# State-space mixer: recurrence in halves, six of 32 input products of a sequence on GpSimd, normalised rows in place

## What was changed

The recurrence and the exponential of each step are made in two halves of 512 tokens, the second recurrence starting from the last column of the first; on VectorE the next step's product and the work for other sequences stand between the two halves, on ScalarE the work for the next sequence stands between the two exponentials. In steps 2, 5, 8, 11, 14 and 17 of each sequence the input product is made by GpSimd, three steps ahead; its row of B comes by DMA from a copy in DRAM, as the rows of C do, and TensorE doesn't spread it. The normalised rows are written over their input `r`, and `y3` is dropped. Waits are counted accordingly.

```diff
-    XT, PX, HS, HC, CS = 3, 3, 3, 3, 4
+    B_ROWS = slice(8, 8 + 16)
+    XT, PX, HS, HC, CS, BS = 3, 3, 3, 3, 4, 2
+    BY_POOL = (2, 5, 8, 11, 14, 17)
+    # pool_steps(s), dve_steps(s): how many of the steps below s have their product on GpSimd, on VectorE
...
         # sync
             def rows_out(b):
                 sp.wait_ge(row_ok, HALVES * (b + 1))
                 sp.dma_start(c_d[b], crow[ROWS, :]).then_inc(row_out, 16)
+                sp.dma_start(b_d[b], crow[B_ROWS, :]).then_inc(row_out, 16)
...
+            def input_row(j):
+                s = POOL_STEPS[j]
+                b, n = s // STEPS, s % NS
+                sp.wait_ge(row_out, 32 * (b + 1))
+                if j >= BS:
+                    sp.wait_ge(px_pool, j - BS + 1)
+                sp.dma_start(bs[:, j % BS, :], b_d[b, n:n + 1, :].to_broadcast([P, CTX])).then_inc(bs_in[j % BS], 16)
...
         # gpsimd
             def read_out(s):
-                pool.wait_ge(scan_done, s + 1)
+                pool.wait_ge(scan_done, HALVES * (s + 1))
...
+            def inputs(s):
+                b, c, j = s // STEPS, (s % STEPS) // NS, pool_steps(s)
+                pool.wait_ge(bs_in[j % BS], 16 * (j // BS + 1))
+                pool.wait_ge(dtx_ok[c], b + 1)
+                if s >= PX:
+                    pool.wait_ge(scan_done, HALVES * (s - PX + 1))
+                pool.tensor_tensor(px[:, s % PX, :], bs[:, j % BS, :], dtx[:, b % 2, c, :], ALU.mult).then_inc(px_pool, 1)
...
+            inputs(POOL_STEPS[0])
             for b in range(BATCH):
                 for k in range(STEPS):
-                    read_out(STEPS * b + k)
+                    s = STEPS * b + k
+                    if s + PX < TOTAL and is_pool(s + PX):
+                        inputs(s + PX)
+                    read_out(s)
...
         # scalar
-            def step(s):
+            def step(s, half):
...
                 if s:
-                    act.wait_ge(scan_done, s)
-                act.activation(pa[:, :], dt[:, b % 2, c, :], ACT.Exp, scale=av[:, c * NS + n:c * NS + n + 1]).then_inc(a_done, 1)
+                    act.wait_ge(scan_done, HALVES * (s - 1) + half + 1)
+                act.activation(pa[:, half_of(half)], dt[:, b % 2, c, half_of(half)], ACT.Exp,
+                               scale=av[:, c * NS + n:c * NS + n + 1]).then_inc(a_done, 1)
...
-                act.activation(crow[ROWS, half_of(half)], pr[ROWS, half_of(half)], ACT.Copy).then_inc(row_ok, 1)
+                act.activation(crow[0:DK, half_of(half)], pr[0:DK, half_of(half)], ACT.Copy).then_inc(row_ok, 1)
...
                 for k in range(STEPS):
-                    step(STEPS * b + k)
+                    step(STEPS * b + k, 0)
                     if b + 1 < BATCH:
                         ahead(b + 1, k)
+                    step(STEPS * b + k, 1)
...
         # tensor
-                    if s + 2 < TOTAL:
+                    if s + 2 < TOTAL and not is_pool(s + 2):
                         spread_b(s + 2)
...
         # vector
             def residual(b, half):
...
                 if b:
-                    dve.wait_ge(y_ok, b)
+                    dve.wait_ge(z_out, 16 * HALVES * b)
...
             def normed(b):
                 dve.wait_ge(pow_done, b + 1)
-                if b:
-                    dve.wait_ge(z_out, 16 * HALVES * b)
                 for t in range(NT):
-                    m = dve.tensor_scalar(y3[:, t, :], r[:, t, :], mv[:, t, 0:1], rstd[:, t:t + 1], ALU.subtract, ALU.mult)
+                    m = dve.tensor_scalar(r[:, t, :], r[:, t, :], mv[:, t, 0:1], rstd[:, t:t + 1], ALU.subtract, ALU.mult)
...
-            def scan(s):
-                dve.wait_ge(px_done, s + 1)
-                dve.wait_ge(a_done, s + 1)
-                if s >= HS:
-                    dve.wait_ge(hc_done, s - HS + 1)
-                dve.tensor_tensor_scan(hs[:, s % HS, :], pa[:, :], px[:, s % PX, :], 0.0, ALU.mult, ALU.add).then_inc(scan_done, 1)
+            def scan(s, half):
+                cols = half_of(half)
+                dve.wait_ge(a_done, HALVES * s + half + 1)
+                if half == 0:
+                    if is_pool(s):
+                        dve.wait_ge(px_pool, pool_steps(s + 1))
+                    else:
+                        dve.wait_ge(px_done, dve_steps(s + 1))
+                    if s >= HS:
+                        dve.wait_ge(hc_done, s - HS + 1)
+                    carried = 0.0
+                else:
+                    dve.wait_ge(scan_done, HALVES * s + 1)
+                    carried = hs[:, s % HS, BANK - 1:BANK]
+                dve.tensor_tensor_scan(hs[:, s % HS, cols], pa[:, cols], px[:, s % PX, cols], carried, ALU.mult,
+                                       ALU.add).then_inc(scan_done, 1)
...
                     s = STEPS * b + k
-                    if s + 1 < TOTAL:
+                    scan(s, 0)
+                    if s + 1 < TOTAL and not is_pool(s + 1):
                         inputs(s + 1)
...
                     if b + 1 < BATCH:
                         ahead(b + 1, k)
-                    scan(s)
+                    scan(s, 1)
```

More of the change, by code:

```diff
@@ L1055, in state_space, with pool_steps, dve_steps, is_pool @@
     ROWS = slice(2 * 16, 3 * 16)
-    XT, PX, HS, HC, CS = 3, 3, 3, 3, 4
+    B_ROWS = slice(8, 8 + 16)
+    XT, PX, HS, HC, CS, BS = 3, 3, 3, 3, 4, 2
+    BY_POOL = (2, 5, 8, 11, 14, 17)
+    def pool_steps(s):
+        return (s // STEPS) * len(BY_POOL) + sum(k < s % STEPS for k in BY_POOL)
+    def dve_steps(s):
+        return s - pool_steps(s)
+    def is_pool(s):
+        return s % STEPS in BY_POOL
+    POOL_STEPS = [b * STEPS + k for b in range(BATCH) for k in BY_POOL]
     with ExitStack() as ctx:
@@ L1067, in state_space @@
         c_d = nc.dram_tensor("readout_rows", [BATCH, NS, CTX], F32, kind="Internal").ap()
+        b_d = nc.dram_tensor("input_rows", [BATCH, NS, CTX], F32, kind="Internal").ap()
         xt = sb("m_xt", [P, XT, NT, P], F32)
@@ L1093, in state_space @@
         cs = sb("m_cs", [P, CS, CTX], F32)
+        bs = sb("m_bs", [P, BS, CTX], F32)
         hs = sb("m_hs", [P, HS, CTX], F32)
@@ L1097, in state_space @@
         r = sb("m_r", [P, NT, P], F32)
-        y3 = sb("m_y3", [P, NT, P], F32)
         st = sb("m_st", [P, NT, 6], F32)
@@ L1150, in state_space @@
         scan_done = sem("m_scan_done")
+        px_pool = sem("m_px_pool")
+        bs_in = [sem(f"m_bs_in{i}") for i in range(BS)]
         cs_in = [sem(f"m_cs_in{i}") for i in range(CS)]
@@ L1182, in store @@
                 for half in range(HALVES):
-                    sp.dma_start(z_d[HALVES * b + half], y3[:, half * TILES:(half + 1) * TILES, :]).then_inc(z_out, 16)
+                    sp.dma_start(z_d[HALVES * b + half], r[:, half * TILES:(half + 1) * TILES, :]).then_inc(z_out, 16)
             def rows_out(b):
@@ L1187, in rows_out @@
                 sp.dma_start(c_d[b], crow[ROWS, :]).then_inc(row_out, 16)
+                sp.dma_start(b_d[b], crow[B_ROWS, :]).then_inc(row_out, 16)
             def readout(s):
                 b, n = s // STEPS, s % NS
-                sp.wait_ge(row_out, 16 * (b + 1))
+                sp.wait_ge(row_out, 32 * (b + 1))
                 if s >= CS:
@@ L1211, in _ @@
                 readout(s)
+            for j in range(BS):
+                input_row(j)
             for b in range(BATCH):
@@ L1221, in _ @@
                         readout(STEPS * b + k + CS - 1)
+                    if k + 2 in BY_POOL[:-BS]:
+                        input_row(len(BY_POOL) * b + BY_POOL.index(k + 2) + BS)
+                    if k == 18 and b + 1 < BATCH:
+                        for i in range(BS):
+                            input_row(len(BY_POOL) * (b + 1) + i)
             store(BATCH - 1)
@@ L1275, in _ @@
         def _(act):
-            def step(s):
+            def step(s, half):
                 b, c, n = s // STEPS, (s % STEPS) // NS, s % NS
-                if n == 0:
+                if n == 0 and half == 0:
                     act.wait_ge(dtx_ok[c], b + 1)
                 if s:
-                    act.wait_ge(scan_done, s)
-                act.activation(pa[:, :], dt[:, b % 2, c, :], ACT.Exp, scale=av[:, c * NS + n:c * NS + n + 1]).then_inc(a_done, 1)
+                    act.wait_ge(scan_done, HALVES * (s - 1) + half + 1)
+                act.activation(pa[:, half_of(half)], dt[:, b % 2, c, half_of(half)], ACT.Exp,
+                               scale=av[:, c * NS + n:c * NS + n + 1]).then_inc(a_done, 1)
             def tokens_hi(b, half):
@@ L1305, in projected @@
                 if b >= 2:
-                    act.wait_ge(px_done, STEPS * (b - 1))
+                    act.wait_ge(px_done, dve_steps(STEPS * (b - 1)))
                 act.activation(xs[0:DK, b % 2, half_of(half)], pr[0:DK, half_of(half)], ACT.Copy).then_inc(xs_hi, 1)
                 if b:
-                    act.wait_ge(row_out, 16 * b)
```

(24 more changed lines are left out.)

## The program it belongs to

```python
x_conv = silu(conv(x_inner) + conv_b)                 # 256 channels, (d)
x_dbl = x_conv @ x_proj_w.T                           # dt_lr (8), B_ssm (16), C_ssm (16)
dt = softplus(dt_lr @ dt_proj_w.T + dt_proj_b)
A = -exp(A_log)                                       # (d, n), n of 16 states
dA = exp(einsum('bld,dn->bldn', dt, A))
dBx = einsum('bld,bln->bldn', dt * x_conv, B_ssm)
# for every token l:  h = dA * h + dBx ;  y = einsum('bdn,bn->bd', h, C_ssm)
y = y + x_conv * D_param
out = (y * silu(z)) @ out_proj_w.T
x = layernorm(x + out)
```

## Where the time went without the edit

| what | value |
|---|---|
| time, median of three runs | 2180.03 us (2179.75 to 2182.02) |
| the profiled execution's own time | 2179.6 us |
| its span in the profile | 2177.8 us |
| recurrences of the mixer (L1591), first and last start | 1545.8 and 2057.1 us |
| busy shares of the span: TensorE, VectorE, ScalarE, GpSimd | 89%, 64%, 43%, 59% |
| from 1720 to 1760 us: busy VectorE, TensorE, GpSimd, ScalarE, of 40 us | 37.35, 33.98, 24.66, 20.20 us |

### Profiler output for the unedited kernel

One profiled execution on the slowest core, in us unless ns is written; L12 is line 12 of the kernel. 1 busy time (PEld: TensorE's weight loads), 2 busy tenths in 40 slices (PEclk: granted clock), 3 DMA queues, 4 the chain that ended last, 5 costly groups with the idle time before them and its releaser, 6 DMA issues. The chain is left out here.

```text
span 2177.8 us, 32780 instructions
## 1 busy us (share of the span) xinstructions
PE 1940.9 (89%) x11122; PEld 1168.7 (54%) x11122; DVE 1387.3 (64%) x1740; ACT 928.9 (43%) x1128; POOL 1290.7 (59%) x847
## 2 busy tenths in 40 slices
PE   6999999999999999999969999995787878876747
PEld 3555555555555555555547888873443434333347
DVE  5656666666566665665624445442698889899875
ACT  2455454554544545545432222223555463552231
POOL 1777777777777777777742222220569586685552
PEclk9999999999999999999979999996699999999975
DMA  2211011010110110101111121102233433333210
GB/s 91 98 44 44 29 43 46 31 43 34 43 43 29 43 46 32 43 29 48 54 61 44 53 91 48 53 5 99 105 136 128 140 123 135 137 135 135 97 58 30
DMA packets 49427, 148.39 MB, mean 68 GB/s; under 512 B 6176, under 2 KB 7328, under 8 KB 47968
## 3 DMA queue, kind: packets, MB, share of 16 engines
q1 hardware_dynamic: 49376, 147.74, 19.3%
HBM read 124.39 MB, written 23.33 MB: 68 GB/s over the span
## 5 line engine op out<-in xcount | busy, mean ns | idle before, releaser
L315 POOL TENSOR_TENSOR a_acc<-a_acc,a_e 128x1024 f32<-128x1024 f32 (+3 forms) x256 | 502.8, 1964 | 88.4 <-ACT a_e L373 76.4
L373 ACT ACTIVATE a_e<-a_ps 128x1024 f32<-128x1024 f32 (+3 forms) x384 | 346.1, 918 | 338.5 <-PE a_ps L489 184.3
L1253 POOL TENSOR_TENSOR m_hc<-m_hs,m_cs 128x1024 f32<-128x1024 f32 x128 | 302.8, 2369 | 153.8 <-DVE m_hs L1591 142.7
L504 PE MATMUL a_po<-a_e,a_v 128*64 128x512 f32 (+3 forms) x1536 | 334.6, 549 | 0.7 <-ACT a_e L373 0.5
L1591 DVE TENSOR_TENSOR_SCAN m_hs<-m_pa,m_px 128x1024 f32<-128x1024 f32 x128 | 292.9, 2288 | 34.4 <-issue 21.3
L575 DVE TENSOR_REDUCE a_part<-a_ps 128x2 f32<-128x1024 f32 (+3 forms) x256 | 252.2, 1017 | 55.0 <-PE a_ps L458 54.9
L315 POOL TENSOR_TENSOR a_acc<-a_e 128x1024 f32<-128x1024 f32 x64 | 153.5, 2398 | 225.4 <-ACT a_e L373 225.4
L1282 ACT ACTIVATE m_pa<-m_dt,m_av 128x1024 f32<-128x1024 f32 x128 | 143.2, 1119 | 265.5 <-DVE m_hs L1591 265.3
L1476 PE MATMUL m_py<-m_hc,m_idf 128*128 128x512 f32 x512 | 248.8, 609 | 8.4 <-POOL m_hc L1253 8.0
L1464 PE MATMUL m_pb<-m_xs,m_sl 128*128 128x512 f32 x256 | 100.2, 474 | 101.5 <-DVE m_px L1584 100.9
L504 PEld LDWEIGHTS a_po<-a_e,a_v 128*64 128x64 f32 x1536 | 95.8, 136 | 166.9 <-issue 109.8
(11 more groups left out here) (198 smaller groups left out, 3554.6 us busy)
## 6 DMA issues: line engine op xcount, KB each, us to landing
m_cs<-readout_rows SPq DMA_DIRECT2D x128, 512.0 KB, 3.6
a_xb<-in_xT SPq DMA_DIRECT2D x32, 512.0 KB, 4.0
attended<-a_ots SPq DMA_DIRECT2D x64, 256.0 KB, 2.0
f_ot<-attended SPq DMA_DIRECT2D x8, 2048.0 KB, 7.9
a_w<-in_wpk SPq DMA_DIRECT2D x32, 257.0 KB, 2.7
a_e<-in_xT SPq DMA_DIRECT2D x4, 512.0 KB, 8.7
f_xt<-in_x_tok SPq DMA_DIRECT2D x8, 256.0 KB, 7.7
f_raw<-in_w_hid SPq DMA_DIRECT2D x2, 1024.0 KB, 8.6
```

Source lines behind the costliest of these rows:

```text
L315: pool.tensor_tensor(acc[:, c, :, lo:BANK], before[:, :, lo:BANK], e[:, slot, :, lo:BANK], ALU.add).then_inc(add_done, 1)
L373: act.activation(e[:, slot, :, lo:BANK], ps[:, at, :, lo:BANK], ACT.Exp).then_inc(s_free, 1)
L504: m = pe.matmul(po[h * DK:(h + 1) * DK, lo:BANK], v[:, slot, j, h * DK:(h + 1) * DK], e[:, exp_no(0, c, j) % ESLOTS, h, lo:BANK], start=(j ...
L1253: pool.tensor_tensor(hc[:, s % HC, :], hs[:, s % HS, :], cs[:, s % CS, :], ALU.mult).then_inc(hc_done, 1)
```

## Measured

Run time went up by 0.67%.

The changed kernel takes 2195.06 us (median of 6 runs, 2193.98 to 2197.32) against 2180.39 us (6 runs): 14.7 us slower, ratio 1.0067, 95% interval 1.0054 to 1.0080. The time is outside the predicted range, and the kernel became slower where a gain was forecast. The profiled execution took 2194.45 us, with a span of 2192.6.

The account below looks back on a forecast made before the run. VectorE was taken to bound the mixer, in a loop with ScalarE. From 2180.39 us before, 46 us saved over four sequences and 23 us given back as waits led to a forecast of 2157 us, range 2140 to 2174.

Parts of the forecast that it names:

- what comes back: Waits returned to VectorE's path: about 6 us at each of three sequence changes, 2 around the normalisation, some at the start; 23 in all.
- the sum: VectorE's mixer path: 46 us less for four sequences from halves and GpSimd products, with 23 us given back as waits.
- The one wait that it had followed: At step 23, ScalarE's softplus waits for GpSimd: this 3.41 us wait should grow to about 5.4 us.
- wait for the normalisation's factor: VectorE, in the steps around the normalisation: 2 us of the saving given back.
- The gain: VectorE's mixer path: a sequence takes 101.5 us, 11.5 less, so 46 us less for four sequences.
- the products on GpSimd: Six steps per sequence without a product on VectorE: 2.36 us each against 3.36; 24 us over four sequences.
- the halves: Recurrence and exponential in halves: a quiet step costs 3.36 us in place of 3.53; 22 us over four sequences.
- the 0.21 us wait for the exponential: VectorE's wait for ScalarE in a 3.53 us step; halves remove it, one half's exponential running under the other's recurrence.
- The rival: GpSimd's backlog makes VectorE wait for state buffers all sequence, some 18 us per change: 2190 us; chance of slower 0.08.
- the row copies by DMA and the normalisation in place: Copies of rows by DMA and normalised rows written over their input: claimed to move nothing on the path.

## Afterwards

### Why the prediction was wrong

**The main cause.** The changed kernel is slower because ScalarE's work for the next sequence stands between the two exponentials of a step. When a piece of it waits for TensorE or GpSimd, the second exponential waits with it, and VectorE with that: VectorE waited 67.4 us in front of second halves. With that work moved behind both exponentials and nothing else changed, the kernel took 2178.8 us in place of 2195.1; before the change it took 2180.4. It gained nothing beyond that, since 63.5 us of waits remained, 27.0 more than before, against 25.8 us that VectorE's path without waits was shorter (449.0 for 474.8). ScalarE did its work in the order of its program in every row looked at. The Trainium skill, page "PSUM — Partial Sum Buffer", section "Engine vs sequencer instructions", calls the queues of ScalarE, VectorE and GpSimd strict FIFO; by that rule a ready exponential can't pass a waiting instruction ahead of it, and the trace agrees: in step 13 the second exponential was free to start at 1726.8 us and started at 1732.5, behind the gated input, which had waited 3.55 us for the convolution, and its table loads.

**The size of what comes back: the step that failed.** The prediction took 46 us off VectorE's path and gave back 23 us of waits: 6 at each of three sequence changes, 2 at the normalisation, some at the start. From the first recurrence to the last step, the path without waits became 28.0 us shorter and the waits grew by 44.2 us (36.5 to 80.7); where the sum made this stretch 23 us shorter, it became 16.2 us longer, and of these 39 us 21 are waits and 18 the gain. The one wait that it had followed came as foreseen: the softplus in step 23, forecast 5.4 us, took 5.35. But the same placement lengthened the waits of most other pieces of that work, which the sum gave no price. For the gated input of step 13 the wait was 1.46 us before and became 5.31; for the second gate it went from 1.37 to 3.57. New ones came in steps 16 and 20 (2.00 and 3.65 us), where the copy and the softplus wait for TensorE. The first gate's fell, from 1.36 to 0.57.

**What it left out: TensorE's clock.** TensorE idled longer for VectorE (4.75 us ahead of step 11's work, 3.17 before), and the clock granted next was 0.50, the lower of its two levels, for about 5 us, where it had been 1.00; the convolution then came later and the next wait grew. VectorE's longer wait for the normalisation's factor is 0.57 of these 1.58 us; the rest wasn't followed. Over the mixer the granted clock fell from 0.97 to 0.90. With TensorE kept busy in these gaps by multiplications with zeros, the clock was 0.97, the wait of step 13 was 2.76 us, and the kernel took 2181.1 us. That is 14.0 us less, nearly as much as the move saves; 10.7 of them lie between the first recurrence and the last step (527.5 to 516.8 us), and the other 3.3, before and behind, aren't explained. The two are not additive: both together gave 2174.5 us. The Trainium skill, page "TensorE: Matmul & The Clock Gate", section "What's actually happening", says that the slow clock is the default and activity lifts it; the traces agree, even for activity that adds zeros.

**The gain: right in kind, too large.** The sum had 46 us for four sequences, 24 from the products on GpSimd and 22 from the halves; VectorE's path without waits became 28.0 us shorter. The products were sized well: a step without one took 2.50 us where 2.36 was forecast, 0.92 below a step with one, so 24 of them give 22 us, and putting them all back on VectorE made that path 25.7 us longer (446.8 to 472.5). The halves were not: a quiet step, one with nothing on VectorE but its product and its recurrence, went from 3.53 to 3.42 us, not 3.36, since the second half, which starts from the first one's last column, holds VectorE for 1.19 and not 1.12 us. And the 0.21 us wait for the exponential existed only in steps with no other VectorE work; in the others, eight in the second sequence, two halves cost 2.31 us where the whole cost 2.20. With the products back on VectorE and ScalarE's work moved behind both exponentials, so that only the halves were left, the path without waits was 472.7 us against 474.8, a gain of 2 us where the sum had 22.

**The rival.** The forecast's way to slower, 2190 us, was a backlog of GpSimd that makes VectorE wait for state buffers, which GpSimd's readout has to free. The time was near, the mechanism wasn't it: in the changed kernel no wait of a recurrence on the readout's buffers is recorded, and with all products taken off GpSimd the kernel was slower still, 2204.9 us. Such a wait does occur with the recurrence whole again and the products on GpSimd: 1.30 us in step 16 of the last three sequences. GpSimd's products did lengthen the wait for the normalisation's factor, as forecast: 3.54 us for 2.97 in the second sequence; without them it was 1.85.

**What stood.** That the row copies by DMA and the normalisation in place lie off the path wasn't tested alone; no recurrence in the trace waits for either. The first recurrence starts between 1541.8 and 1545.9 us among the halved kernels; this scatter isn't explained. The changed kernel started 2.5 us earlier than before (1543.3 for 1545.8), and lost 16.2 us from there to the last step (527.5 for 511.3).

### What to carry to other kernels

Splitting an operation to break a loop between two engines also makes new places between the parts: work that waits for third engines belongs behind the last part, or it holds the other part hostage. Count a wait that a split removes only in the steps that have it, and follow each piece of interleaved work to the engine that feeds it, not only the worst one. When the path gets shorter or its waits longer, look at what TensorE idles through: here its granted clock fell to 0.50 behind such a gap, and the work behind it came back late onto the path.

### What the runs showed of the hardware

Multiplications by a matrix of zeros held TensorE's granted clock up: 0.97 over the mixer against 0.90. The recurrence over 512 columns took 1.20 us starting from zero and 1.27 to 1.28 us starting from a column in memory; over 1,024 columns it took 2.29. GpSimd's operations kept their length when six more per sequence ran beside VectorE's: 2359 ns against 2369.
